# A pre-norm decoder on 8 cores: the end of its first cross attention in another order, key tiles added on VectorE for the softmax sums, and more dummy matmuls

## The chip, the cores and the metric

The kernel is one launch on the 8 cores of a Trainium2 chip. Every core runs the same program on its own data, with no transfer between cores. The metric is the device time of the slowest core in microseconds; it was 101.7 us in the median of 3 runs (100.14 to 102.04).

## What is computed

Six residual steps in a row on a stream of 4 x 256 x 128, each after a layer norm; softmax attention over the 256 keys of a context is the part that the change touches. Cut to that:

```python
def _L0_xattn_ref(x, y, Wq, bq, Wk, bk, Wv, bv, Wo, bo):
    ...                                     # 8 heads of 16; y has 96 columns
    scores = jnp.einsum('bhqd,bhkd->bhqk', q, k) / math.sqrt(D_HEAD)
    attn = jax.nn.softmax(scores, axis=-1)
    out = jnp.einsum('bhqk,bhkd->bhqd', attn, v)
    return out.transpose(0, 2, 1, 3).reshape(B, S, D_EMBED) @ Wo.T + bo

x = x + _L0_attn_ref(_layernorm(x), ...)    # stage A: windowed attention
x = x + _L0_xattn_ref(_layernorm(x), ctx_768, ...)   # stage B: cross attention, 8 heads
x = x + _L0_ffn_ref(_layernorm(x), ...)     # stage C: 16 experts, top 2, and a shared one
x = x + _L1_attn_ref(_layernorm(x), ...)    # stage D: retention
x = x + _L1_xattn_ref(_layernorm(x), ctx_768, ...)   # stage E: cross attention, 16 heads
x = x + _L1_ffn_ref(_layernorm(x), ...)     # stage F: 8 experts, top 2
return x
```

## The kernel before

Two cores share one of the four sequences. Stages A to D hold all 256 positions on both (two tiles of 128), stages E and F only the core's own 128. All is float32 in SBUF but the dummy operand. Five engine programs run side by side and meet through semaphores; the order on every engine is that of one list, `PLAN`, whose entries are "stage.step" and from which each engine takes the steps that it has a function for. So each engine works strictly in the list's order, and a wait holds back all that stands behind it.

The end of stage B, which the change is about, works so. The scores of all 8 heads are made twice, first with queries on the partitions to find each query's maximum (`scores_max`, L527, and `maxima` on VectorE, L1008), then with keys on the partitions (`scores_exp`, L565) from queries that hold the maximum as one more column (`shift_queries` L540, `queries_shifted` on ScalarE L823 and on VectorE L996). Round 0 of that is query tile 0, round 1 is query tile 1. ScalarE takes exponentials of two banks at a time (`exponentials`, L831): instruction k of four writes `pT[:, 2k:2k+2, :]`, in which each row of 512 columns is (key tile 0: two heads, key tile 1: two heads). For each k, TensorE then multiplies a [128 keys x 32] operand with those exponentials, once of ones for the sums (`cross_sums`, step "den") and once of the values (`cross_values`, step "pv"); both go through `cross_part` (L586), 8 matmuls of 128 columns each, 4 for each key tile. In the profile each float32 matmul is two records. The results of k = 0 and 1 (query tile 0) gather in banks 5 and 4, of k = 2 and 3 in banks 1 and 0. VectorE takes the reciprocal of the sums (L1026) and multiplies (L1030) for a tile (`normalise`, step "on", two steps for each tile), TensorE projects it (`project_out`, L606), VectorE adds it to the stream (`residual`, L960), and the norm of stage C follows: statistics (L936, L942), a power on GpSimd (L387), the scaling (L946), a transpose on TensorE (L461).

`keep_busy` (L468) issues dummy matmuls of 128x512 in bfloat16 with an operand of zeros: "B.busy.7.9" is nine of them into bank 7. They wait only for that operand, and nothing reads what they write. Stage E has the same attention over 16 heads (scores L530, shift L546, scores again L568, L586), with a clip on VectorE (L1014, L1020) and a single query tile. Stage F has gate and up products (L661), VectorE and GpSimd work on them (L1108, L440, L1088), then a transpose (L711), a copy (L857) and the down projection (L703).

Of the kernel before, what the change touches and what calls it, by code (L numbers as in the profile page):

```python
# [9 lines left out]
ALU = mybir.AluOpType  # L10
# [6 lines left out]
P = 128  # L17
# [4 lines left out]
NT = SEQ // P  # L22
# [35 lines left out]
PAIRS = 4  # L58
# [6 lines left out]
COUNTS = {}  # L65
for names, per in [
        ("xt0 xnT0", dict.fromkeys("ABCDEF", 1)),
        ("ve rs xn", {"A": 2, "B": 2, "C": 2, "D": 2, "E": 1, "F": 1}),
        ("xt1 xnT1", dict.fromkeys("ABCD", 1)),
        ("x", {"A": 2, "B": 2, "C": 2, "D": 1, "E": 1}),  # L70
        ("y", {"A": 2, "B": 2, "D": 1, "E": 1}),
        ("xr", dict.fromkeys("ABE", 1)),
        ("q", {"A": 1, "B": 2, "D": 2, "E": 1}),
        ("k", {"A": 1}),
        ("pn pt pts", {"A": NW}),
        ("v", dict.fromkeys("AD", 1)),
# [49 lines left out]
for name in """  # L126
    B.clear B.clear A.busy.7.9 A.stats A.aggr A.stats A.aggr A.root A.root A.xn A.xn A.turn A.xnT A.busy.2.1 A.turn A.xnT1
    A.busy.2.1 A.bias A.qz A.qkv A.kz A.scores A.max A.max A.max A.vs B.kp B.kv E.kv A.exp A.share A.share A.share A.share A.share
    A.share B.lift B.lift A.turn_p A.pT A.pT A.pT A.o A.oT B.kz E.lift A.y A.y E.kp E.kz A.sum A.sum B.stats B.stats B.aggr
    B.busy.1.4 B.root B.aggr B.root E.lift B.xn B.xn E.lift B.bias B.turn B.xnT B.turn B.xnT1 B.q E.lift B.busy.1.2 B.qzA B.qzV B.s1  # L130
    B.s1 B.mx E.kx B.s1 B.mx B.mt B.busy.6.2 B.qdA B.mx B.s2 B.p B.mx B.mt B.qdV B.p B.den B.s2 B.p B.pv B.den B.on B.pv B.den B.p
    B.on B.pv B.den B.clear B.y B.sum C.stats B.pv B.on B.on B.sel C.aggr B.y B.sum C.busy.6.7 C.root C.stats C.aggr C.root C.xn
    C.xn C.turn C.xnT C.turn C.xnT1 C.lg C.route C.gu C.th C.gu C.busy.5.2 C.route C.pl C.gu C.th C.ga C.pick C.h C.pick C.pick
    C.weigh C.gu C.z C.th C.ga C.weigh C.h C.busy.5.2 C.gu C.cw3 C.cw3 C.cw3 C.cw3 C.cw3 C.th C.ga C.h C.gu C.th C.ga C.h C.th C.cwt
    C.cwT C.ga C.h C.gu C.cb C.cb C.ga C.h C.th C.gu C.cwh C.cwh C.z C.z C.cb C.ga C.th C.cwh C.z C.h C.cwh C.gu C.z C.ga C.th C.cb
    C.cwh C.z C.h C.cwh C.z C.ga C.cwh C.h C.z C.cwh C.z C.sum C.sum D.busy.1.8 D.stats D.aggr D.stats D.root D.aggr D.root D.xn
    D.xn D.turn D.xnT D.turn D.xnT1 D.qkv D.lift D.lift D.vp D.lift D.vs D.lift D.s1 D.lift D.s1 D.sm D.st D.stA D.sm0 D.ub D.mask
    D.mask D.mask D.ownx D.ownx D.o D.busy.3.2 D.o D.o D.o D.st2 D.o D.busy.3.3 D.st2 D.st2 D.st2 D.owno D.owno D.av D.busy.3.5 D.gv
    D.gv D.gv D.gr D.gv D.norm D.y D.sum E.busy.3.8 E.stats E.aggr E.root E.bias E.xn E.turn E.xnT E.q E.busy.3.2 E.qzA E.qzA E.s1
    E.s1 E.mx E.s1 E.mx E.cl E.mt E.busy.4.3 E.qdA E.s2 E.mx E.p E.mx E.cl E.mt E.busy.1.2 E.qdV E.s2 E.p E.pc E.den E.p E.pv E.pc  # L140
    E.den E.pv E.p E.pc E.den E.pv E.pc E.den E.pv E.on E.on E.busy.4.3 E.y E.sum F.busy.3.9 F.stats F.aggr F.root F.xn F.turn F.xnT
    F.lg F.gu F.busy.5.1 F.gu F.route F.route F.pl F.pick F.pick F.pick F.weigh F.weigh F.gw F.gw F.tu F.th F.gw F.gw F.tu
    F.busy.6.3 F.h F.th F.ht F.h F.ht F.z F.hT F.z F.out F.hT
""".split():
# [15 lines left out]
def bass_decoder_kernel(nc, x, ctxT, rows, wctx, packs, out):  # L160
    with ExitStack() as ctx:
        def sb(name, shape, dt=F32):
            return ctx.enter_context(nc.sbuf_tensor(name, shape, dt))
# [14 lines left out]
        for n, cols in enumerate(PACKS):  # L178
            t = sb(f"pack{n}", [P, sum(w for _, w in cols)])
# [274 lines left out]
        def _(pe):  # L454
# [115 lines left out]
                            if g % 2 and t == NT - 1 and T == (stage == "B"):  # L570
                                last.then_inc(sem("s2"), 1)

            def cross_part(stage, k, banks, lhs, name):

                ready = "p" if stage == "B" else "pc"
                pe.wait_ge(sem(ready), due(ready, stage, k + 1))
                if k == 0:
                    pe.wait_ge(sem("mx"), due("mx", stage))
                    pe.wait_ge(sem("qdV"), due("qdV", stage))
                w = k % 2  # L580
                pairs = PAIRS // COUNTS["o"][stage]
                slot = w if stage == "B" else k
                for t in range(NT):
                    for c in range(QUADS):
                        n = 2 * k + c // 2
                        last = mm(ps[32 * c:32 * c + 32, banks[stage][k // pairs], 0:P], lhs(HEADS[stage] // QUADS * c + slot, slot, t),  # L586
                                  pT[:, n, (2 * t + c % 2) * P:(2 * t + c % 2 + 1) * P],
                                  start=(k % pairs == 0 and t == 0), stop=(k % pairs == pairs - 1 and t == NT - 1), skip_group_check=True)
                if k % pairs == pairs - 1:
                    last.then_inc(sem(name), 1)  # L590

            def cross_sums(stage, k):

                if k == 0:
                    pe.wait_ge(sem("ones_set"), 32 // DB + 32 // DE)
                cross_part(stage, k, SUM_BANK, lambda h, j, t: ones[stage][:, j, :], "den")

            def cross_values(stage, k):

                if k == 0:  # L600
                    pe.wait_ge(sem("vs", stage), due("vs", stage))
                cross_part(stage, k, O_BANK, lambda h, j, t: v_st[stage][:, t, h, :], "o")

# [311 lines left out]
        def _(dve):  # L915
# [100 lines left out]
            def clip(stage, k):  # L1016
# [196 lines left out]
            def group_norm(stage, k):  # L1213
# [4 lines left out]
            todo = {"stats": norm_stats, "aggr": norm_moments, "xn": norm, "xnT1": turn_copy, "qzV": queries_copy, "qdV": queries_shifted,  # L1218
                    "mx": maxima, "cl": clamp, "on": normalise, "route": route, "pick": pick,
                    "weigh": weigh, "ga": gate, "h": hidden, "cwh": weigh_hidden, "gw": weigh_gate_up, "out": finish,  # L1220
                    "lift": cross_lift, "pc": clip, ("C", "sum"): experts_sum,
                    ("A", "qz"): window_queries, ("A", "max"): window_max, ("A", "share"): window_share,
                    ("D", "lift"): retention_lift, 
                    ("D", "mask"): causal, ("D", "ownx"): own_stream, ("D", "owno"): own_output,
# [109 lines left out]
```

## Time and profile before

| | us |
|---|---|
| median of 3 runs (lowest, highest) | 101.7 (100.14, 102.04) |
| the profiled execution, its own time | 100.98 |
| its span on the slowest core (core 4), first to last instruction | 98.9 |
| spans of the other cores | 97.7 to 98.6 |
| busy: TensorE, VectorE, ScalarE, GpSimd | 82.3, 57.9, 27.5, 20.1 |

The profile shows one core's span, cut in pieces by engine. What lies around the span (start and end of the launch) is 100.98 - 98.9 = 2.1 us here. TensorE's busy share of 83% holds 79 dummy matmuls, so it is no measure of how near the engine is to its limit; the chain of waits and the rows of single stages are what to read. "Granted clock" is the share of TensorE's 2.4 GHz that it was given, 1.0 or 0.5 (1.2 GHz).

### The profile page before, as it was taken

What the parts mean: (1) busy time and instruction counts of PE and PEld (TensorE: products, weight loads), DVE (VectorE), ACT (ScalarE), POOL (GpSimd) and SP (SyncE); (2) the same over time, 40 slices, a digit from 0 to 9 for tenths busy, and PEclk for the clock granted to TensorE, in tenths of its full rate; (3) what the DMA queues carried; (4) which work ended last, traced back from release to release, by engine and by line L of the source; (5) the groups of instructions that cost most, each with busy time, mean ns of one, the idle gap of its engine ahead of it and who ended that gap; (6) DMA issues with size and microseconds to landing.
All of it is one profiled execution on the core that took longest, in us unless ns stands there. A gap on an engine that the chain in (4) does not pass through costs nothing.

```text
span 98.9 us, 1957 instructions; the slowest of 8 cores (97.7 to 98.9 us)
## 1 busy us (share of the span) xinstructions
PE 82.3 (83%) x766; PEld 52.3 (53%) x766; DVE 57.9 (59%) x171; ACT 27.5 (28%) x67; POOL 20.1 (20%) x45
## 2 busy tenths in 40 slices
PE   5989976778799478999999699997687999998570
PEld 1248761464588338876886354534333458546250
DVE  1435946359505764978966389784139655644831
ACT  5116544102549012424110135000210277002320
POOL 7610209950000130130001204412200000020410
PEclk9999999999999999999999999999999589999999
DMA  2989999900000000000000000000000000000000
GB/s 51 170 217 236 343 310 323 372 38 0 7 7 0 0 0 7 0 0 0 0 0 0 0 3 0 7 0 0 0 0 0 3 0 7 7 0 0 0 0 27
DMA packets 1673, 5.28 MB, mean 53 GB/s; under 512 B 320, under 2 KB 928, under 8 KB 1536
## 3 DMA queue, kind: packets, MB, share of 16 engines
q1 hardware_dynamic: 1664, 5.15, 17.9%
q8 instruction: 6, 0.10, 0.4%
q14 instruction: 3, 0.02, 0.1%
HBM read 5.09 MB, written 0.07 MB: 52 GB/s over the span
## 4 chain that ended last, share of the span: by engine, by line
PE 57%; DVE 23%; issue 6%; POOL 5%; DMA 3%; ACT 3%; DVEq 0%; POOLq 0%
PE ps L658 8%; PE ps L586 7%; PE ps L468 5%; PE ps L695 5%; POOL rstd L387 4%; PE ps L568 3%; DMA first<-x_dram 3%; PE ps L606 3%; PE ps L461 2%; PE ps L527 2%; DVE xn L946 2%; PE ps L565 2%; PE ps L765 2%; PE ps L743 2%; DVE rden L1026 2%
## 5 line engine op out<-in xcount | busy, mean ns | idle before, releaser
L468 PE MATMUL ps<-idle_in 128*128 128x512 bf16 x79 | 22.7, 411 | 1.2 <-DVE idle_in L1227 1.2
L387 POOL TENSOR_TENSOR rstd<-mv,neghalf 128x1 f32<-128x1 f32 x10 | 5.4, 551 | 50.1 <-DVE mv L942 50.1
L468 PEld LDWEIGHTS ps<-idle_in 128*128 128x128 bf16 x79 | 8.0, 106 | 8.4 <-issue 2.5
L831 ACT ACTIVATE pT<-ps 128x1024 f32<-128x1024 f32 x8 | 7.8, 1022 | 5.2 <-PE ps L568 2.7
L658 PE MATMUL ps<-xnT,pack 128*128 128x256 f32 x36 | 9.0, 387 | 0.0
L793 ACT COPY xnT<-ps 128x128 f32<-128x128 f32 x6 | 1.6, 266 | 25.9 <-PE ps L461 25.9
L658 PEld LDWEIGHTS ps<-xnT,pack 128*128 128x128 f32 x36 | 6.5, 190 | 1.2 <-issue 0.2
L1008 DVE TENSOR_REDUCE shift_E<-ps 128x4 f32<-128x1024 f32 x4 | 4.7, 1220 | 3.3 <-PE ps L530 3.3
L849 ACT ACTIVATE th<-ps 128x256 f32<-128x256 f32 x9 | 3.5, 384 | 9.9 <-PE ps L658 9.4
L1008 DVE TENSOR_REDUCE shift_B<-ps 128x4 f32<-128x1024 f32 x4 | 4.6, 1219 | 1.5 <-PE ps L527 1.5
L695 PE MATMUL ps<-pack,hT 128*128 128x128 f32 x36 | 5.1, 283 | 0.0
L1026 DVE RECIPROCAL rden<-ps 128x128 f32<-128x128 f32 x3 | 2.9, 952 | 3.7 <-PE ps L586 3.7
L695 PEld LDWEIGHTS ps<-pack,hT 128*128 128x128 f32 x36 | 4.7, 191 | 0.6 <-DVE hT L1094 0.2
L606 PE MATMUL ps<-pack,oT 128*128 128x128 f32 x12 | 2.7, 318 | 2.8 <-DVE oT L1030 1.5
L461 PE MATMUL ps<-first,xn 128*128 128x128 f32 x10 | 3.2, 322 | 2.1 <-DVE xn L946 1.9
L1077 DVE SCALAR_TENSOR_TENSOR ga<-th,ps 128x256 f32<-128x256 f32 x9 | 3.7, 416 | 2.0 <-ACT th L849 2.0
L461 PEld LDWEIGHTS ps<-first,xn 128*128 128x128 f32 x10 | 1.4, 138 | 6.0 <-DVE xn L946 5.9
L606 PEld LDWEIGHTS ps<-pack,oT 128*128 128x128 f32 x12 | 1.7, 188 | 4.5 <-DVE oT L1030 2.3
L527 PE MATMUL ps<-kC_B,qC_B 32*128 32x256 f32 x32 | 3.1, 393 | 0.9 <-DVE shift_B L1008 0.6
L1082 DVE SCALAR_TENSOR_TENSOR hT<-ga,ps 128x256 f32<-128x256 f32 x9 | 3.8, 418 | 0.1
L1163 DVE TENSOR_TENSOR scm<-ps,pack 128x1024 f32<-128x1024 f32 x3 | 3.5, 1219 | 0.3 <-PE ps L743 0.3
L530 PE MATMUL ps<-kE,qC_E 32*128 32x512 f32 x16 | 3.1, 624 | 0.6 <-DVE shift_E L1008 0.6
(178 smaller groups left out, 145.7 us busy)
## 6 DMA issues: line engine op xcount, KB each, us to landing
pack<-pack_dram SPq DMA_DIRECT2D x1, 1736.0 KB, 11.8
pack<-pack_dram SPq DMA_DIRECT2D x1, 897.0 KB, 14.1
pack<-pack_dram SPq DMA_DIRECT2D x1, 772.0 KB, 15.1
pack<-pack_dram SPq DMA_DIRECT2D x2, 192.0 KB, 10.4
rows_sb<-rows_dram SPq DMA_DIRECT2D x1, 320.0 KB, 6.6
wctx_sb<-wctx_dram SPq DMA_DIRECT2D x1, 288.0 KB, 5.4
pack<-pack_dram SPq DMA_DIRECT2D x1, 257.5 KB, 4.2
first<-x_dram SPq DMA_DIRECT2D x1, 192.0 KB, 2.8
```

The costliest lines, as they stand in the source:

```text
L387: G.tensor_tensor(rstd[:, k:k + 1], mv[:, k, 1:2], neghalf[:, 0:1], ALU.pow).then_inc(sem("rs"), 1)
L461: tr(ps[:, T_BANK[stage][k], 0:P], xn[:, k, :], ident).then_inc(sem(f"xt{k}"), 1)
L468: mm(ps[:, bank, :], idle_in[:, 0:P], idle_in[:, :], start=True, stop=True)
L527: last = mm(ps[:, S1_BANK["B"][r][g], T * SEQ:(T + 1) * SEQ], qC["B"][row_tile(g), T, r * P:(r + 1) * P], kC["B"][row_tile(g), T, :], star ...
L586: last = mm(ps[32 * c:32 * c + 32, banks[stage][k // pairs], 0:P], lhs(HEADS[stage] // QUADS * c + slot, slot, t), pT[:, n, (2 * t + c % 2 ...
L606: mm(ps[:, Y_BANK[stage][k], 0:DM], oT[:, k * P:(k + 1) * P], W[f"{stage.lower()}_wo"], start=True, stop=True).then_inc(sem("y"), 1)
L658: last = mm(ps[:, k % 4, n * SEQ:(n + 1) * SEQ], lhs, xnT[:, :], start=True, stop=True)
L695: last = mm(ps[:, 7, t * DM:(t + 1) * DM], hT[:, k, t * P:(t + 1) * P], w, start=(k == 0 and t == 0), stop=(k == BLOCKS), skip_group_check ...
L831: A(pT[:, 2 * k:2 * k + 2, :], two_banks(*S2_BANK[stage][k]), ACT.Exp, scale=(DM // HEADS[stage]) ** -0.5).then_inc(sem("p"), 1)
L1008: V.tensor_reduce(o, scores, AX.X, ALU.max, negate=True).then_inc(sem("mx"), 1)
L1026: step_done(V.reciprocal(rden[:, u], ps[:, SUM_BANK[stage][u], 0:P]), "sums")
L1082: V.scalar_tensor_tensor(hT[:, k], ga[:, k % 2], 0.5, ps[:, k % 4, SEQ:2 * SEQ], ALU.mult, ALU.mult).then_inc(sem("h"), 1)
```

## The change

In stage B:

- VectorE adds the exponentials of the two key tiles for k = 0, 1 and 2 (new step "ks", `add_keys`): three additions of 128x512, from `pT` into the new buffer `kS`. The sums of these k then take 4 matmuls on `kS` in place of 8 on `pT`. k = 3 is as before, with 8.
- The steps at the end are in another order: the second round of scores stands ahead of every sum, both value steps of query tile 0 stand ahead of the sums, the last sums stand ahead of the last values. On VectorE both tiles are normalised before the first one is added to the stream.
- One dummy matmul stands ahead of the second round of scores and one between the two projections.
- The waits of `cross_part` move to `cross_sums` and `cross_values`; `cross_sums` waits for "ks" (k < 3), or for the last exponentials (k = 3).

In stage E two dummy matmuls stand behind the last scores for the maxima, ahead of the first shift. In stage F the last group of dummies has six in place of three. Nothing else moves.

```diff
+        ("ks", {"B": PAIRS - 1}),
...
-    B.s1 B.mx E.kx B.s1 B.mx B.mt B.busy.6.2 B.qdA B.mx B.s2 B.p B.mx B.mt B.qdV B.p B.den B.s2 B.p B.pv B.den B.on B.pv B.den B.p
-    B.on B.pv B.den B.clear B.y B.sum C.stats B.pv B.on B.on B.sel C.aggr B.y B.sum C.busy.6.7 C.root C.stats C.aggr C.root C.xn
...
+    B.s1 B.mx E.kx B.s1 B.mx B.mt B.busy.6.2 B.qdA B.mx B.s2 B.p B.mx B.mt B.busy.4.1 B.qdV B.p B.s2 B.ks B.ks B.pv B.pv B.den B.den
+    B.p B.ks B.on B.p B.on B.pv B.den B.den B.pv B.on B.clear B.y B.busy.7.1 B.on B.sum C.stats B.sel C.aggr B.y B.sum C.busy.6.7
...
+    E.busy.3.2 E.qzA E.qzA E.s1 E.s1 E.mx E.s1 E.mx E.busy.3.2 E.cl E.mt E.busy.4.3 E.qdA E.s2 E.mx E.p E.mx E.cl E.mt E.busy.1.2
...
-    F.busy.6.3 F.h F.th F.ht F.h F.ht F.z F.hT F.z F.out F.hT
...
+    F.gw F.tu F.th F.gw F.gw F.tu F.busy.6.6 F.h F.th F.ht F.h F.ht F.z F.hT F.z F.out F.hT
...
+        kS = sb("kS", [P, 2 * (PAIRS - 1), 2 * P])
...
+            def cross_part(stage, k, banks, lhs, name, added=False):
+
+                pairs = PAIRS // COUNTS["o"][stage]
+                slot = k % 2 if stage == "B" else k
+                for t in range(1 if added else NT):
+                    for c in range(QUADS):
+                        n = 2 * k + c // 2
+                        p = kS[:, n, c % 2 * P:(c % 2 + 1) * P] if added else pT[:, n, (2 * t + c % 2) * P:(2 * t + c % 2 + 1) * P]
+                        last = mm(ps[32 * c:32 * c + 32, banks[stage][k // pairs], 0:P], lhs(HEADS[stage] // QUADS * c + slot, slot, t), p,
+                                  start=(k % pairs == 0 and t == 0), stop=(k % pairs == pairs - 1 and t == (0 if added else NT - 1)),
+                                  skip_group_check=True)
+                if k % pairs == pairs - 1:
+                    last.then_inc(sem(name), 1)
+
+            def cross_sums(stage, k):
+
+                if k == 0:
+                    pe.wait_ge(sem("mx"), due("mx", stage))
+                    pe.wait_ge(sem("qdV"), due("qdV", stage))
+                    pe.wait_ge(sem("ones_set"), 32 // DB + 32 // DE)
+                added = stage == "B" and k < PAIRS - 1
+                if added:
+                    pe.wait_ge(sem("ks"), due("ks", stage, k + 1))
+                else:
+                    ready = "p" if stage == "B" else "pc"
+                    pe.wait_ge(sem(ready), due(ready, stage))
+                cross_part(stage, k, SUM_BANK, lambda h, j, t: ones[stage][:, j, :], "den", added)
...
+            def add_keys(stage, k):
+
+                dve.wait_ge(sem("p"), due("p", "B", k + 1))
+                V.tensor_tensor(kS[:, 2 * k:2 * k + 2, :], pT[:, 2 * k:2 * k + 2, 0:2 * P], pT[:, 2 * k:2 * k + 2, 2 * P:4 * P],
+                                ALU.add).then_inc(sem("ks"), 1)
```

One effect of the new `cross_sums` is in stage E: there each sums step now waits for all four clips ("pc" complete) where it waited for its own, k + 1.

TensorE at the end of stage B, before. `vb` is the value operand, `ones_b` that of ones; L540 is the second shift, L565 the second round of scores, L606 the projections.

```order
L540 MATMUL ps<-first,shift_B 128x128 x2
L586 MATMUL ps<-pT,ones_b 32x128 x8
L565 MATMUL ps<-qS_B,kC_B 128x128 x16
L586 MATMUL ps<-pT,vb 32x128 x8
L586 MATMUL ps<-pT,ones_b 32x128 x8
L586 MATMUL ps<-pT,vb 32x128 x8
L586 MATMUL ps<-pT,ones_b 32x128 x8
L586 MATMUL ps<-pT,vb 32x128 x8
L586 MATMUL ps<-pT,ones_b 32x128 x8
L606 MATMUL ps<-pack,oT 128x128
L586 MATMUL ps<-pT,vb 32x128 x8
L606 MATMUL ps<-pack,oT 128x128
```

The same place in the changed kernel, where `cross_part` is L583 and the projections are L615:

```order
L542 MATMUL ps<-first,shift_B 128x128 x2
L470 MATMUL ps<-idle_in 128x512
L567 MATMUL ps<-qS_B,kC_B 128x128 x16
L583 MATMUL ps<-pT,vb 32x128 x16
L583 MATMUL ps<-kS,ones_b 32x128 x8
L583 MATMUL ps<-pT,vb 32x128 x8
L583 MATMUL ps<-kS,ones_b 32x128 x4
L583 MATMUL ps<-pT,ones_b 32x128 x8
L583 MATMUL ps<-pT,vb 32x128 x8
L615 MATMUL ps<-pack,oT 128x128
L470 MATMUL ps<-idle_in 128x512
L615 MATMUL ps<-pack,oT 128x128
```

No sums stand ahead of the second round of scores any more, sums are 20 matmuls in place of 32, and the last values no longer stand between the projections.

VectorE from the shifted queries of round 1 to the statistics of stage C, before:

```order
L996 TENSOR_SCALAR qS_B<-ps,pack 128x128 x2
L1026 RECIPROCAL rden<-ps 128x128
L1030 TENSOR_TENSOR oT<-ps,rden 128x128
L960 TENSOR_TENSOR xs<-ps,xr 128x128
L936 BN_STATS stats<-xs 128x6
L1026 RECIPROCAL rden<-ps 128x128
L1030 TENSOR_TENSOR oT<-ps,rden 128x128
L942 BN_AGGR mv<-stats 128x2
L960 TENSOR_TENSOR xs<-ps,xr 128x128
```

And in the changed kernel:

```order
L1005 TENSOR_SCALAR qS_B<-ps,pack 128x128 x2
L1034 TENSOR_TENSOR kS<-pT 128x512 x3
L1041 RECIPROCAL rden<-ps 128x128
L1045 TENSOR_TENSOR oT<-ps,rden 128x128
L1041 RECIPROCAL rden<-ps 128x128
L1045 TENSOR_TENSOR oT<-ps,rden 128x128
L969 TENSOR_TENSOR xs<-ps,xr 128x128
L945 BN_STATS stats<-xs 128x6
L951 BN_AGGR mv<-stats 128x2
L969 TENSOR_TENSOR xs<-ps,xr 128x128
```

The three additions stand ahead of the first reciprocal, and the second reciprocal no longer stands behind the first tile's residual, which waits for a projection.

TensorE in stage E, before, from the last scores for the maxima to the first sums and values (L530, and L568 for the second scores; `ones_e` and `ve` are the operands of ones and of values):

```order
L530 MATMUL ps<-kE,qC_E 128x512 x8
L546 MATMUL ps<-first,shift_E 128x128
L468 MATMUL ps<-idle_in 128x512 x3
L568 MATMUL ps<-qS_E,kC_E 128x256 x8
L546 MATMUL ps<-first,shift_E 128x128
L468 MATMUL ps<-idle_in 128x512 x2
L568 MATMUL ps<-qS_E,kC_E 128x256 x8
L586 MATMUL ps<-pT,ones_e 32x128 x8
L586 MATMUL ps<-pT,ve 32x128 x8
```

And in the changed kernel:

```order
L532 MATMUL ps<-kE,qC_E 128x512 x8
L470 MATMUL ps<-idle_in 128x512 x2
L548 MATMUL ps<-first,shift_E 128x128
L470 MATMUL ps<-idle_in 128x512 x3
L570 MATMUL ps<-qS_E,kC_E 128x256 x8
L548 MATMUL ps<-first,shift_E 128x128
L470 MATMUL ps<-idle_in 128x512 x2
L570 MATMUL ps<-qS_E,kC_E 128x256 x8
L583 MATMUL ps<-pT,ones_e 32x128 x8
L583 MATMUL ps<-pT,ve 32x128 x8
```

The order gains the two dummies alone; after it, sums and values alternate as before, four of each. What also differs is the value that the first sums wait for: "pc" at 4 in the changed kernel, at 1 before.

## Rows read from the trace of the kernel before

**Rows 1.** Spans and granted clock of two cores: core, span, mean granted clock.
```profile
core 3: 98.3 us, clock 1.000
core 4: 98.9 us, clock 0.983
```

**Rows 2.** Chain that ended last, core 4: start us, us, what.
```profile
29.05 2.76 PE ps L586 x96
```

**Rows 3.** Timeline of TensorE, core 4, stage B: start us, us, engine, line, operation, [idle before].
```profile
27.30 0.65 PE L586 MATMUL ps<-pT,ones_b 128*32 128x128 f32 x16 [0.79 <-DVE qS_B L996]
27.88 1.17 PE L565 MATMUL ps<-qS_B,kC_B 32*128 32x128 f32 x32
```

**Rows 4.** Timeline of ScalarE, core 4, stage B: third and fourth exponentials.
```profile
29.08 1.94 ACT L831 ACTIVATE pT<-ps 128x1024 f32<-128x1024 f32 x2 [1.24 <-PE ps L565]
...
30.00 1.02 ACT L831 ACTIVATE pT<-ps 128x1024 f32<-128x1024 f32 x1
```

**Rows 5.** Timeline of VectorE, core 4, from the last shifted queries to stage C.
```profile
26.55 0.61 DVE L996 TENSOR_SCALAR qS_B<-ps,pack 128x128 f32<-128x128 f32 x2 [1.14 <-PE ps L540]
30.13 0.96 DVE L1026 RECIPROCAL rden<-ps 128x128 f32<-128x128 f32 x1 [2.97 <-PE ps L586]
...
32.59 0.29 DVE L936 BATCH_NORM_STATS2 stats<-xs 128x6 f32<-128x128 f32 x1
32.80 0.94 DVE L1026 RECIPROCAL rden<-ps 128x128 f32<-128x128 f32 x1
33.77 0.29 DVE L1030 TENSOR_TENSOR oT<-ps,rden 128x128 f32<-128x128 f32 x1
...
34.64 0.29 DVE L960 TENSOR_TENSOR xs<-ps,xr 128x128 f32<-128x128 f32 x1 [0.47 <-PE ps L606]
...
35.30 0.21 DVE L942 BATCH_NORM_AGGREGATE mv<-stats 128x2 f32<-128x12 f32 x1
35.42 0.29 DVE L946 TENSOR_SCALAR xn<-xs,mv,rstd 128x128 f32<-128x128 f32 x1
```

**Rows 6.** Groups by line and shape, core 4: xcount | busy us, mean ns | idle before.
```profile
L1163 DVE TENSOR_TENSOR scm<-ps,pack 128x1024 f32<-128x1024 f32 x3 | 3.5, 1219 | 0.3 <-PE ps L743 0.3
...
L1020 DVE TENSOR_SCALAR pT<-pT 128x1024 f32<-128x1024 f32 x4 | 2.8, 692 | 1.3 <-ACT pT L831 1.3
...
L1151 DVE TENSOR_TENSOR qTd<-ps,pack 128x512 f32<-128x512 f32 x2 | 1.3, 686 | 0.0
```

**Rows 7.** Timeline of VectorE, core 4: the fourth clip of stage E.
```profile
83.86 0.69 DVE L1020 TENSOR_SCALAR pT<-pT 128x1024 f32<-128x1024 f32 x1 [0.22 <-ACT pT L831]
```

**Rows 8.** Timeline of TensorE, core 4, stage E: first shift, second scores, sums.
```profile
75.91 0.46 PE L546 MATMUL ps<-first,shift_E 128*128 128x128 f32 x2 [0.30 <-DVE shift_E L1014]
...
80.72 1.15 PE L568 MATMUL ps<-qS_E,kC_E 32*128 32x256 f32 x16 [0.19 <-DVE qS_E L992]
81.79 0.64 PE L586 MATMUL ps<-pT,ones_e 128*32 128x128 f32 x16
...
82.69 0.62 PE L586 MATMUL ps<-pT,ones_e 128*32 128x128 f32 x16
...
84.61 0.64 PE L586 MATMUL ps<-pT,ones_e 128*32 128x128 f32 x16
```

**Rows 9.** Stretch 76.5 to 79.9 us: length, busy by engine, clock, DMA; core 4.
```profile
76.50:79.90 3.40, 3.40 (x21) 1.77 (x20) 1.70 (x3) 1.18 (x3) 0.00 (x0) 0.50 0.01 2
```

**Rows 10.** The same stretch on core 3.
```profile
76.50:79.90 3.40, 2.88 (x25) 1.40 (x24) 2.58 (x5) 1.89 (x4) 0.00 (x0) 1.00 0.01 2
```

**Rows 11.** Timeline of TensorE, core 7, end of stage F: transposes, down projections.
```profile
93.39 0.77 PE L711 MATMUL ps<-first,hF 128*128 128x128 f32 x4 [1.61 <-DVE hF L1088]
94.30 1.99 PE L703 MATMUL ps<-pack,hTF 128*128 128x128 f32 x8
```

**Rows 12.** The same on core 3, with the dummies ahead of it.
```profile
91.46 0.81 PE L468 MATMUL ps<-idle_in 128*128 128x512 bf16 x3
...
94.80 1.16 PE L703 MATMUL ps<-pack,hTF 128*128 128x128 f32 x8
```

More of the change, by code:

```diff
@@ L130 @@
     B.busy.1.4 B.root B.aggr B.root E.lift B.xn B.xn E.lift B.bias B.turn B.xnT B.turn B.xnT1 B.q E.lift B.busy.1.2 B.qzA B.qzV B.s1
-    B.s1 B.mx E.kx B.s1 B.mx B.mt B.busy.6.2 B.qdA B.mx B.s2 B.p B.mx B.mt B.qdV B.p B.den B.s2 B.p B.pv B.den B.on B.pv B.den B.p
-    B.on B.pv B.den B.clear B.y B.sum C.stats B.pv B.on B.on B.sel C.aggr B.y B.sum C.busy.6.7 C.root C.stats C.aggr C.root C.xn
-    C.xn C.turn C.xnT C.turn C.xnT1 C.lg C.route C.gu C.th C.gu C.busy.5.2 C.route C.pl C.gu C.th C.ga C.pick C.h C.pick C.pick
@@ L134 @@
[L134 to L141, printed above, removed]
@@ L142 @@
-    F.lg F.gu F.busy.5.1 F.gu F.route F.route F.pl F.pick F.pick F.pick F.weigh F.weigh F.gw F.gw F.tu F.th F.gw F.gw F.tu
-    F.busy.6.3 F.h F.th F.ht F.h F.ht F.z F.hT F.z F.out F.hT
+    B.s1 B.mx E.kx B.s1 B.mx B.mt B.busy.6.2 B.qdA B.mx B.s2 B.p B.mx B.mt B.busy.4.1 B.qdV B.p B.s2 B.ks B.ks B.pv B.pv B.den B.den
+    B.p B.ks B.on B.p B.on B.pv B.den B.den B.pv B.on B.clear B.y B.busy.7.1 B.on B.sum C.stats B.sel C.aggr B.y B.sum C.busy.6.7
+    C.root C.stats C.aggr C.root C.xn C.xn C.turn C.xnT C.turn C.xnT1 C.lg C.route C.gu C.th C.gu C.busy.5.2 C.route C.pl C.gu C.th
@@ new lines @@
+    C.ga C.pick C.h C.pick C.pick C.weigh C.gu C.z C.th C.ga C.weigh C.h C.busy.5.2 C.gu C.cw3 C.cw3 C.cw3 C.cw3 C.cw3 C.th C.ga C.h
+    C.gu C.th C.ga C.h C.th C.cwt C.cwT C.ga C.h C.gu C.cb C.cb C.ga C.h C.th C.gu C.cwh C.cwh C.z C.z C.cb C.ga C.th C.cwh C.z C.h
+    C.cwh C.gu C.z C.ga C.th C.cb C.cwh C.z C.h C.cwh C.z C.ga C.cwh C.h C.z C.cwh C.z C.sum C.sum D.busy.1.8 D.stats D.aggr D.stats
+    D.root D.aggr D.root D.xn D.xn D.turn D.xnT D.turn D.xnT1 D.qkv D.lift D.lift D.vp D.lift D.vs D.lift D.s1 D.lift D.s1 D.sm D.st
@@ new lines @@
+    D.stA D.sm0 D.ub D.mask D.mask D.mask D.ownx D.ownx D.o D.busy.3.2 D.o D.o D.o D.st2 D.o D.busy.3.3 D.st2 D.st2 D.st2 D.owno
+    D.owno D.av D.busy.3.5 D.gv D.gv D.gv D.gr D.gv D.norm D.y D.sum E.busy.3.8 E.stats E.aggr E.root E.bias E.xn E.turn E.xnT E.q
+    E.busy.3.2 E.qzA E.qzA E.s1 E.s1 E.mx E.s1 E.mx E.busy.3.2 E.cl E.mt E.busy.4.3 E.qdA E.s2 E.mx E.p E.mx E.cl E.mt E.busy.1.2
+    E.qdV E.s2 E.p E.pc E.den E.p E.pv E.pc E.den E.pv E.p E.pc E.den E.pv E.pc E.den E.pv E.on E.on E.busy.4.3 E.y E.sum F.busy.3.9
@@ L144 @@
+    F.stats F.aggr F.root F.xn F.turn F.xnT F.lg F.gu F.busy.5.1 F.gu F.route F.route F.pl F.pick F.pick F.pick F.weigh F.weigh F.gw
+    F.gw F.tu F.th F.gw F.gw F.tu F.busy.6.6 F.h F.th F.ht F.h F.ht F.z F.hT F.z F.out F.hT
 """.split():
@@ L571, in scores_exp, with cross_values @@
                                 last.then_inc(sem("s2"), 1)
-            def cross_part(stage, k, banks, lhs, name):
+            def cross_part(stage, k, banks, lhs, name, added=False):
[22 more added lines that the diff above has]
+                cross_part(stage, k, SUM_BANK, lambda h, j, t: ones[stage][:, j, :], "den", added)
+            def cross_values(stage, k):
                 ready = "p" if stage == "B" else "pc"
@@ L579, in cross_part @@
                     pe.wait_ge(sem("qdV"), due("qdV", stage))
[L580 to L600, printed above, removed]
                     pe.wait_ge(sem("vs", stage), due("vs", stage))
@@ L1220, in _ @@
                     "weigh": weigh, "ga": gate, "h": hidden, "cwh": weigh_hidden, "gw": weigh_gate_up, "out": finish,
-                    "lift": cross_lift, "pc": clip, ("C", "sum"): experts_sum,
+                    "lift": cross_lift, "pc": clip, "ks": add_keys, ("C", "sum"): experts_sum,
                     ("A", "qz"): window_queries, ("A", "max"): window_max, ("A", "share"): window_share,
```

## The prediction

> **What bounds the kernel now.** I read four views in turn. The spans by core come first: the slowest core, 4, ran 98.9 us at a mean clock of 0.983, core 3 ran 98.3 us at 1.000 [rows 1]. So the cores do the same work and part of their difference is TensorE's clock. Second, the chain of waits. It passes through every stage and rests on no transfer once the inputs are in; in stage B it goes through 96 records of sums and values in one block of 2.76 us [rows 2]. Third, the timelines of single engines at the places that are edited. Fourth, the busy time and clock of stretches on several cores. What the reader is to see is that the program is one long dependency: a delay anywhere on the chain moves everything behind it by as much, and idle time off it costs nothing.
>
> The sum is made against the profiled execution: 100.98 us, a span of 98.9 and 2.1 around it. The median of the runs shown is 0.7 above it.
>
> **Stage B.** The sums of k = 0 stood ahead of the second round of scores and began at 27.30, when VectorE's shifted queries were there; the scores followed at 27.88 [rows 3]. Without them the scores start at 27.30, 0.58 earlier. The new dummy ahead of them fills TensorE's wait for those queries (0.79 us idle in [rows 3]; a dummy is 0.27 at most, three in 0.81 [rows 12]) and costs nothing. The third exponentials then start at 28.50 in place of 29.08 and, at 1.02 each, end at 29.52, the fourth at 30.44 in place of 31.02 [rows 4].
>
> The additions: VectorE ended the shifted queries at 27.16 and then idled 2.97 us [rows 5], so two of three additions lie in idle time. The third waits for the third exponentials, 29.52. Its price is not in the trace. The nearest row is an addition's sibling of the same shape, 128x512 in float32, at 686 ns [rows 6]. The bounds are 1.22 us (1024 elements, two inputs) and 0.35 us (half of the 692 ns of 1024 elements with one input, SBUF to SBUF) [rows 6]. I take 0.69, with the next instruction 0.60 behind its start, as the pair of 512 shows: 1.3 us busy for two that overlap a little. The Trainium skill (VectorE: DVE Perf Modes, "The perf-mode tier table") keeps a float32 tensor_tensor at one element a cycle and lets only one-input instructions take two; by it 0.69 is right, and by the cheaper row the sum below would be 0.3 lower. No row here has such an addition with both inputs in SBUF.
>
> So the first reciprocal starts at 29.56 + 0.60 = 30.16, where it was 30.13 [rows 5]. A multiply follows a reciprocal by 0.97 (32.80 to 33.77) and an independent instruction a short one by 0.21 (32.59 to 32.80) [rows 5]. The first multiply is at 31.13, the second reciprocal at 31.34, the second multiply at 32.31, where it was 33.77. That reciprocal needs the last sums: TensorE has the scores until 28.4, then at 0.44 to 0.45 for 8 matmuls two value steps (29.3), 8 sum matmuls (29.7), the third values (30.15), four sum matmuls when the third addition is there (30.3 to 30.5) and eight more after the fourth exponentials, to 30.95; so it is ready in time, with 0.2 to spare. Gain at the second multiply: 1.46. From there the first tile's residual, statistics and aggregate (0.21 + 0.33 + 0.33 behind each other) stand ahead of the second residual, which came 0.87 behind the multiply [rows 5] and now comes 0.99 behind it, since an aggregate holds the next instruction for 0.12 (35.30 to 35.42) [rows 5]. So stage C starts 1.46 - 0.12 = **1.3 us earlier**; with the bounds of the addition 0.8 to 1.6. The dummy between the projections lies in a wait of 0.8 us for the second multiply.
>
> **Stage E, the wait.** This is the term that turns the sum. `cross_sums` now waits, in stage E and for k = 0 already, for all four clips. The fourth runs from 83.86 to 84.55 [rows 7]. Before, the first sums started at 81.79, the fourth at 84.61, just when that clip was done [rows 8]. Behind the waiting instruction on TensorE stand all eight steps of sums and values, and before the fourth sums there are six of them. They were hidden in ScalarE's and VectorE's time for exponentials and clips, and are now laid end to end behind it. Two steps take 82.69 - 81.79 = 0.90 [rows 8], so six take 2.7, or 2.6 at the pace of the block in [rows 2] (2.76 for six, less its tail). The fourth sums start at 84.6 + 2.65 in place of 84.6: **2.65 us later**, and the reciprocal, the projection and stage F with them. The clips don't wait for sums, so nothing gives it back. All at 2.4 GHz.
>
> **Stage E, the clock.** The second scores end at 81.87 [rows 8] and TensorE then has nothing until 84.6: 2.7 us idle. In this kernel the clock fell twice after much shorter gaps: on core 4 it was 0.50 (1.2 GHz) from 76.5 to 79.9, where core 3, in the same step, kept 1.00 [rows 9, 10]; on core 7 at the end, behind an idle of 1.61 us, where 8 records took 1.99 us as against 1.16 on core 3 [rows 11, 12]. So I expect it to fall on most cores here. What follows the gap is 3.5 us of matmuls with no one else to wait for, most of them on the path, so a drop as long as the one shown (3.4 us) costs up to 1.7 us, less if it begins within the gap: 1.0 to 1.7, and I take **1.5 us** for the core that ends last.
>
> **The dummies.** The two in stage E, at most 0.54 together, lie where TensorE idled 0.30 us for the clamp on VectorE [rows 8]; with the overlap of the last scores' records they fit, or make the shift 0.2 late, which I leave out. They should take away the drop at 76.5 on core 4 [rows 9]. The three more in stage F, at most 0.81, fit into the 1.61 us idle and make the drop at the end rarer, up to 1.99 - 1.16 = 0.8 us on a core [rows 11, 12]. The slowest core without drops is then core 3: 98.3, as measured, or 0.6 under the span of 98.9 [rows 1].
>
> **The sum.** 98.9 - 0.6 - 1.3 + 2.65 + 1.5 = 101.15, and with 2.1 around it 103.2 us. The median stands 0.7 above the profiled time, part of which is such drops on other cores; I add 0.1 and say **103.3 us**.
>
> **Rivals.**
> - *The clock holds over the gap in stage E.* Core 3 held it at 76.5 [rows 10], so a gap need not cost; but none there is near 2.7 us. Time 103.2 - 1.5 = 101.7. The Trainium skill (TensorE: Matmul & The Clock Gate, "Why this matters for your kernels") blames falls on idle gaps over a certain length, and this gap stays a little under it; by that rule this rival holds. The falls behind short gaps in [rows 9, 11] speak against it. Chance 0.10.
> - *The low clock lasts two stretches, or falls again,* so that shorter steps behind it run slow too: another 1.7, 104.9. For it: dummies at half speed then delay the projection. Against: in [rows 9] it came back after 3.4 us of steady work. Chance 0.13.
> - *The additions are dear or late* (1.22 each, or the sums of k = 3 late): a gain of 0.8 or less in stage B, 103.8 to 104.6. Chance 0.10.
> - *Faster: the wait in stage E is hidden.* It decides if the fourth clip were done when the first sums can start; it would have to end 2.7 us before where it does [rows 7, 8]. Then B's gain and the dummies stand alone: 98.9 - 0.6 - 1.3 + 2.1 = 99.1 us. Chance 0.04.
>
> **How the numbers follow.** My forecast has 0.63, and its own range is 102.4 to 104.2. From 101.8 to 104.4 holds it, part of the clock rival, most of the third and the lower edge of the second: 0.8. A measurement can tell some 2% from no change, so slower means above 103.7. That is a quarter of the forecast (0.16), nearly all of the second rival (0.12) and most of the third (0.08): 0.36. Faster, under 99.7, is the fourth alone: 0.04. The rest, 0.60, is within 2%.
>
> **What would show it.** The second round of scores in stage B starts 0.14 us behind the shifted queries; three additions of 0.69 us, the third at 3.0 us behind the first shifted query's start; the second multiply 1.4 to 1.5 us nearer to that start. In stage E: TensorE idle for about 2.7 us behind the second scores, released by the fourth clip; all eight steps in a row behind it; a granted clock of 0.5 on most cores there. Stage F's end at 1.0 more often. I am wrong if the first sums of stage E start before the last clip, if they run at full clock on all cores, or if the first reciprocal of stage B starts later than 30.5.

## The result and the profile after

| | before | after |
|---|---|---|
| median, us (lowest to highest) | 101.33 (100.14 to 102.04), 4 runs | 103.9 (103.69 to 104.12), 4 runs |
| ratio, 95% interval | 1 | 1.029 (1.0248 to 1.0331) |
| profiled execution, us | 100.98, span 98.9 | 103.75, span 101.6 |

The change makes the kernel 2.9% slower. The forecast was 103.3 us and the time lies in its range (101.8 to 104.4), but on the side of "slower", to which it gave 0.36, and not of "within 2%", to which it gave 0.60. The ratios here and below leave out executions more than 1.5% above the fastest of their kernel, as the one of 102.04 us, so they can differ from those of the medians (2.5% here).

Spans and mean granted clock of the cores after, which answer to [rows 1]:

```profile
core 0: 100.4 us, clock 0.983
core 1: 98.7 us, clock 1.000
core 2: 101.6 us, clock 0.965
core 3: 100.6 us, clock 0.980
...
core 6: 101.3 us, clock 0.983
core 7: 101.1 us, clock 0.983
```

Before, too, just one core kept the full clock, core 3; the other seven had mean clocks of 0.978 to 0.988, but the slowest span was only 0.6 us above that of core 3. After, the one core with the full clock is 2.9 us ahead of the slowest. What is new is what a low clock costs, not how many cores have one. In all four executions of the changed kernel the slowest core had 0.964 or 0.965. The page of the slowest core, 2, says where: the line of TensorE's clock over 40 slices of 2.54 us, and two of its costliest groups.

```profile
PEclk9999999999999999999999999999999955799999
...
L583 PE MATMUL ps<-pT,ones_e 128*32 128x128 f32 x64 | 4.3, 411 | 2.8 <-DVE pT L1029 2.8
L1041 DVE RECIPROCAL rden<-ps 128x128 f32<-128x128 f32 x3 | 2.9, 952 | 6.3 <-PE ps L583 6.3
```

The fives begin in the slice at 81.3 us. The sums of stage E waited 2.8 us for the clips, and VectorE then waited 6.3 us for the sums. TensorE there, from the second scores to the projection (this answers to [rows 8]; start us, us, engine, line, operation, idle before it):

```profile
77.94 1.15 PE L570 MATMUL ps<-qS_E,kC_E 32*128 32x256 f32 x16 [0.35 <-ACT pT L840]
81.92 1.08 PE L583 MATMUL ps<-pT,ones_e 128*32 128x128 f32 x16 [2.84 <-DVE pT L1029]
...
87.01 0.99 PE L583 MATMUL ps<-pT,ones_e 128*32 128x128 f32 x16
87.81 0.63 PE L583 MATMUL ps<-pT,ve 128*32 128x128 f32 x16
...
97.28 0.77 PE L720 MATMUL ps<-first,hF 128*128 128x128 f32 x4 [0.96 <-DVE hF L1103]
98.19 1.16 PE L712 MATMUL ps<-pack,hTF 128*128 128x128 f32 x8
```

And the granted clock of that stretch on core 2 (from:to; us, then busy time of PE, PEld, DVE, ACT and POOL, then the clock):

```profile
80.90:84.30 3.40, 2.38 (x48) 2.41 (x52) 0.69 (x1) 0.14 (x1) 0.00 (x0) 0.50 0.02 5
84.30:87.70 3.40, 3.40 (x72) 3.40 (x67) 0.00 (x0) 0.00 (x0) 0.00 (x0) 0.50 0.00 0
87.70:92.00 4.30, 3.91 (x38) 1.92 (x31) 2.39 (x6) 0.00 (x0) 0.55 (x1) 1.00 0.02 4
```

The clock was at 0.50, that is 1.2 GHz, for 6.8 us, from within the gap until nearly the end of the block, though TensorE was busy in all of the second half. Core 1 ran the same block at 1.00 throughout:

```profile
81.82 0.65 PE L583 MATMUL ps<-pT,ones_e 128*32 128x128 f32 x16 [2.83 <-DVE pT L1029]
...
84.44 0.65 PE L583 MATMUL ps<-pT,ones_e 128*32 128x128 f32 x16
```

The reciprocal that waits for the block, on core 1:

```profile
85.14 0.96 DVE L1041 RECIPROCAL rden<-ps 128x128 f32<-128x128 f32 x1 [3.47 <-PE ps L583]
```

and on core 2:

```profile
88.06 0.96 DVE L1041 RECIPROCAL rden<-ps 128x128 f32<-128x128 f32 x1 [6.29 <-PE ps L583]
```

From the first sums to the fourth sums core 1 took 2.62 us, and to the reciprocal 3.32; core 2 took 6.14 (81.92 to 88.06) and core 3, 4.99 (81.98 to 86.97), with this reciprocal:

```profile
86.97 0.96 DVE L1041 RECIPROCAL rden<-ps 128x128 f32<-128x128 f32 x1 [5.13 <-PE ps L583]
```

So the low clock cost 2.82 us on core 2 and 1.67 on core 3. On the other five cores it cost 1.3 to 1.7.

Stage B on core 2, first the second round of scores on TensorE:

```profile
26.90 1.17 PE L567 MATMUL ps<-qS_B,kC_B 32*128 32x128 f32 x32 [0.75 <-DVE qS_B L1005]
```

and VectorE from the shifted queries, which answers to [rows 5]:

```profile
26.19 0.61 DVE L1005 TENSOR_SCALAR qS_B<-ps,pack 128x128 f32<-128x128 f32 x2 [1.14 <-PE ps L542]
26.72 1.49 DVE L1034 TENSOR_TENSOR kS<-pT 128x512 f32<-128x512 f32 x2
29.16 0.69 DVE L1034 TENSOR_TENSOR kS<-pT 128x512 f32<-128x512 f32 x1 [0.95 <-ACT pT L840]
29.77 0.95 DVE L1041 RECIPROCAL rden<-ps 128x128 f32<-128x128 f32 x1
30.75 0.29 DVE L1045 TENSOR_TENSOR oT<-ps,rden 128x128 f32<-128x128 f32 x1
30.96 0.95 DVE L1041 RECIPROCAL rden<-ps 128x128 f32<-128x128 f32 x1
31.94 0.29 DVE L1045 TENSOR_TENSOR oT<-ps,rden 128x128 f32<-128x128 f32 x1
...
32.92 0.25 DVE L969 TENSOR_TENSOR xs<-ps,xr 128x128 f32<-128x128 f32 x1
```

An addition takes 0.69 us and holds the next instruction for 0.61. The second multiply starts 5.75 us behind the first shifted query, against 33.77 - 26.55 = 7.22 before: 1.47 us nearer.

### The profile page after: what moved, and what is told of

The parts are those of the page before. It is cut to its first block, busy times and chain, and to the rows that moved or that the text cites. A ratio compares the mean times of both kernels' runs of the same rounds, so it can differ in the third digit from the quotient of the medians.

```text
span 101.6 us, 1918 instructions; the slowest of 8 cores (98.7 to 101.6 us)
## 1 busy us (share of the span) xinstructions
PE 82.9 (82%) x741; PEld 54.7 (54%) x749; DVE 59.5 (59%) x174; ACT 27.3 (27%) x67; POOL 20.2 (20%) x45
## 3 DMA queue, kind: packets, MB, share of 16 engines
HBM read 5.09 MB, written 0.07 MB: 51 GB/s over the span
## 4 chain that ended last, share of the span: by engine, by line
PE 58%; DVE 21%; ACT 8%; issue 6%; POOL 5%; DVEq 0%; POOLq 0%
PE ps L470 9%; PE ps L667 8%; PE ps L583 6%; PE ps L704 4%; ACT pT L840 4%; POOL rstd L389 3%; DVE rden L1041 3%; PE ps L567 2%; PE ps L529 2%; PE ps L570 2%; PE ps L532 2%; PE ps L774 2%; PE ps L463 2%; DVE xn L955 2%; PE ps L615 2%
## 5 line engine op out<-in xcount | busy, mean ns | idle before, releaser
L470 PEld LDWEIGHTS ps<-idle_in 128*128 128x128 bf16 x86 | 8.5, 105 | 9.5 <-issue 3.3
L583 PE MATMUL ps<-pT,ones_e 128*32 128x128 f32 x64 | 4.3, 411 | 2.8 <-DVE pT L1029 2.8
L583 PEld LDWEIGHTS ps<-pT,ones_e 128*32 128x32 f32 x64 | 3.2, 170 | 3.2 <-issue 3.2
L615 PE MATMUL ps<-pack,oT 128*128 128x128 f32 x12 | 2.7, 318 | 2.2 <-DVE oT L1045 0.9
L583 PE MATMUL ps<-pT,ve 128*32 128x128 f32 x64 | 4.0, 382 | 0.0
```

Source lines behind the costliest of these rows:

```text
L470: mm(ps[:, bank, :], idle_in[:, 0:P], idle_in[:, :], start=True, stop=True)
L615: mm(ps[:, Y_BANK[stage][k], 0:DM], oT[:, k * P:(k + 1) * P], W[f"{stage.lower()}_wo"], start=True, stop=True).then_inc(sem("y"), 1)
```

## The experiments

**The wait and the clock in stage E, and the dummies.** Four kernels, 3 rounds, beside 19 runs of the kernel before (101.1 us).

*e1_own_wait*: the changed kernel, where each sums step waits for its own clip again.

```diff
-                    pe.wait_ge(sem(ready), due(ready, stage))
+                    pe.wait_ge(sem(ready), due(ready, stage, k + 1))
```

> The changed kernel, in which each sums step of stage E waits for its own clip again (k + 1). Theory (the wait for all four clips costs 2.65 us, and the idle it makes costs 1.5 to 2.8 us more through TensorE's clock): 99.0 to 99.7 us, TensorE's first sums of stage E 1 us behind the second scores, granted clock 1.0 there on all cores. Rival (the loss lies in stage B or in the dummies of stages E and F): 102.5 to 103.9 us. Rival (the wait costs, the clock does not): the wait gives back 2.65, so 101.2 us.

Measured: 99.03 us (98.9 to 99.16), ratio 0.980 (0.974 to 0.986). Nothing but this number in a wait stands between 103.9 and 99.03. Stage E on its slowest core, 5 (span 97.0):

```profile
78.76 1.15 PE L570 MATMUL ps<-qS_E,kC_E 32*128 32x256 f32 x16 [0.35 <-ACT pT L840]
79.84 0.65 PE L583 MATMUL ps<-pT,ones_e 128*32 128x128 f32 x16
...
82.66 0.64 PE L583 MATMUL ps<-pT,ones_e 128*32 128x128 f32 x16
```

The first sums follow the scores with no gap, and the fourth start 2.82 us behind the first, just when the fourth clip is there. The clock was 0.999 or 1.000 on all cores of the profiled execution.

*e2_wait_alone*: the kernel before, with nothing but the later wait in stage E (in `cross_part`, for the sums).

```diff
-                    pe.wait_ge(sem(ready), due(ready, stage, k + 1))
+                    pe.wait_ge(sem(ready), due(ready, stage, None if stage == "E" and name == "den" else k + 1))
```

> The kernel before, with nothing but the wait of stage E's first sums set to all four clips. Theory: 101.3 + 2.65 + 0.9 (a drop of the clock at the new gap in place of the lesser ones before) = 104.9 us, between 104.3 and 105.6, so slower than the full change by what its other parts gain. Rival (the wait is harmless by itself): 101.3 us. Rival (wait without clock): 104.0 us.

Measured: 104.62 us (103.89 to 106.17), ratio 1.031 (1.022 to 1.041). All eight cores of the profiled execution had a mean clock of 0.981 to 0.983. Stage E on core 1, TensorE and then the reciprocal:

```profile
83.66 0.65 PE L586 MATMUL ps<-pT,ones_e 128*32 128x128 f32 x16 [2.79 <-issue]
...
85.17 1.16 PE L586 MATMUL ps<-pT,ve 128*32 128x128 f32 x16
86.03 1.16 PE L586 MATMUL ps<-pT,ones_e 128*32 128x128 f32 x16
...
88.65 0.96 DVE L1026 RECIPROCAL rden<-ps 128x128 f32<-128x128 f32 x1 [5.09 <-PE ps L586]
```

Here the first two steps still ran at 0.65 and later ones at 1.16, so on this core the clock fell behind the gap, where on core 2 above it fell within it. And it did not fall there on every core. On core 0 the reciprocal waited only 3.42 us:

```profile
87.19 0.96 DVE L1026 RECIPROCAL rden<-ps 128x128 f32<-128x128 f32 x1 [3.42 <-PE ps L586]
```

Cores 0, 6 and 7 ran this block at full clock behind the same 2.79 us of idle; their low clock came earlier, around the first shift of stage E, where this kernel lacks the two dummies of the changed one. The other five lost 1.67 us each (5.09 - 3.42) here. In time alone the interval of the ratio (103.3 to 105.2 us) holds both the 104.9 and the 104.0 of the rival without a clock; it is the rows that show the clock. The wait alone gives the slowdown, without anything of stage B.

*e3_gap_filled*: the changed kernel with 12 dummies in the gap, behind the last scores.

```diff
-    E.qdV E.s2 E.p E.pc E.den ...
+    E.qdV E.s2 E.busy.1.12 E.p E.pc E.den ...
```

> The changed kernel with twelve more dummy matmuls in stage E, between the second scores and the sums, where TensorE idles 2.84 us; 12 x 0.21 = 2.6 us, so they fit. The wait for all four clips stays. Theory: the clock stays at 1.0 and only the wait's 2.65 us is left: 101.7 us, between 101.3 and 102.3. Rival (all of the loss is the wait itself): 103.9 us, with a clock that changes nothing. Rival (the dummies delay the sums): above 103.9.

Measured: 101.68 us (101.46 to 102.84, 10 runs), ratio 1.006 (1.003 to 1.010). TensorE on core 7:

```profile
79.65 2.76 PE L470 MATMUL ps<-idle_in 128*128 128x512 bf16 x12
82.56 0.65 PE L583 MATMUL ps<-pT,ones_e 128*32 128x128 f32 x16
...
85.17 0.65 PE L583 MATMUL ps<-pT,ones_e 128*32 128x128 f32 x16
```

The wait is still there: the first sums start 0.15 us behind the end of the fourth clip, as on core 2 above, so the dummies don't delay them. The block behind it now runs at full clock everywhere: the reciprocal waits 3.47 or 3.48 us on all eight cores, as on core 1 of the changed kernel. So this run separates the two: of the 4.9 us between the changed kernel and e1_own_wait, 103.9 - 101.68 = 2.2 are the clock and 101.68 - 99.03 = 2.65 the wait itself. The first number compares kernels run at different times; by the ratios, 1.029 and 1.006, the clock is 2.3% of the time before.

*e4_dummies_alone*: the kernel before, with the two dummies of stage E and six in stage F in place of three.

```diff
-    E.s1 E.mx E.s1 E.mx E.cl ...
+    E.s1 E.mx E.s1 E.mx E.busy.3.2 E.cl ...
-    F.busy.6.3 F.h F.th ...
+    F.busy.6.6 F.h F.th ...
```

> The kernel before with the two dummies of stage E and the three more of stage F alone. Theory: no low clock at the first shift of stage E on any core and less of it at the end of stage F; 100.5 to 101.0 us against 101.3. Rival (they hold nothing and fit into idle time): 101.3. Rival (they delay the shift): 101.5.

Measured: 100.21 us (99.95 to 101.6), ratio 0.991 (0.988 to 0.995), the clock 0.998 to 1.000 on all cores and spans of 97.2 to 98.1. The dummies bring 0.9 us, since the slowest core no longer has a drop.

**Stage B, part by part.** Four kernels, 5 rounds, beside 16 runs of before (101.19 us). Each is e1_own_wait with one thing changed.

*e5_stage_b_alone*: without the dummies of stages E and F.

```diff
-    ... E.s1 E.mx E.busy.3.2 E.cl ...
+    ... E.s1 E.mx E.cl ...
-    ... F.busy.6.6 F.h ...
+    ... F.busy.6.3 F.h ...
```

> The stage B part alone, with each sums step of stage E waiting for its own clip, and stages E and F with the dummies of before. Theory: the second multiply of stage B 5.8 us behind the first shifted queries (7.2 before), 1.3 us off the time, and the low clock in stages E and F as before: 99.8 us against 101.1, ratio 0.987. Rival (a part of B's gain is lost between its end and the last instruction): 100.4 or more.

Measured: 99.78 us (99.69 to 100.48), ratio 0.989 (0.986 to 0.992). So stage B alone brings 1.1% (0.8 to 1.4): 1.1 us by the ratio, 1.4 by the two medians. Core 5, the slowest of the profiled run, had the drop in stage E that the two dummies are there for, and a second, smaller one at the end of stage F:

```profile
75.00 0.73 PE L548 MATMUL ps<-first,shift_E 128*128 128x128 f32 x2 [0.30 <-DVE shift_E L1023]
75.53 1.49 PE L470 MATMUL ps<-idle_in 128*128 128x512 bf16 x3
76.94 1.87 PE L570 MATMUL ps<-qS_E,kC_E 32*128 32x256 f32 x16
```

Three dummies took 1.49 us, where they take 0.81 in e1_own_wait, and the scores 1.87 in place of 1.15.

*e6_order_no_adds*: the new order, but no additions; the sums are 32 matmuls on `pT`.

```diff
-                added = stage == "B" and k < PAIRS - 1
+                added = False
```

(and "ks" is no step of VectorE's).

> As the kernel with its own waits and all dummies (99.0 us, ratio 0.980), but without the additions: all sums of stage B take 8 matmuls on the exponentials, in the new order. Theory: the last sums are ready at about 31.7 on the clock of the old profile in place of 31.1 and the second reciprocal waits for them, 0.4 us later than with the additions: 99.4 us, ratio 0.984. Rival (the additions are what makes the gain): 1.3 us later, 100.3. Rival (they are worth nothing): 99.0.

Measured: 99.5 us (99.23 to 100.36 in six runs, 108.2 in a seventh), ratio 0.987 (0.983 to 0.992). VectorE on core 7:

```profile
26.96 0.61 DVE L1005 TENSOR_SCALAR qS_B<-ps,pack 128x128 f32<-128x128 f32 x2 [1.14 <-PE ps L542]
...
33.10 0.29 DVE L1045 TENSOR_TENSOR oT<-ps,rden 128x128 f32<-128x128 f32 x1
```

The second multiply is 6.14 us behind the first shifted query, as against 5.75 with the additions: they are worth 0.39 us of the 1.47.

*e7_old_vector_order*: the additions and the early scores, but the second tile is normalised behind the first tile's residual, as in the kernel before.

```diff
-    ... B.pv B.on B.clear B.y B.busy.7.1 B.on B.sum C.stats B.sel ...
+    ... B.pv B.clear B.y B.busy.7.1 B.sum C.stats B.on B.on B.sel ...
```

> As the kernel with its own waits and all dummies (99.0 us, ratio 0.980), but VectorE does the first tile's residual and statistics ahead of the second tile's reciprocal, as before. Theory: the reciprocal stands behind the first projection again, 1.18 us later, and 0.12 comes back: 1.06 us slower, 100.1 us, ratio 0.990; so the order on VectorE is most of the 1.3. Rival (the earlier scores and fewer sums make the gain): 99.2.

Measured: 100.94 us (99.65 to 102.1, 12 runs), ratio 0.997 (0.994 to 1.001). That misses the 100.1 expected. The order itself costs what was expected: on core 5 the second multiply is at 33.23, 6.98 behind the first shifted query at 26.25, or 1.23 later than in e1_own_wait. What I had not thought of is in TensorE's timeline:

```profile
31.52 0.38 PE L470 MATMUL ps<-idle_in 128*128 128x512 bf16 x1
33.57 0.54 PE L615 MATMUL ps<-pack,oT 128*128 128x128 f32 x2 [1.68 <-DVE oT L1045]
33.90 3.19 PE L470 MATMUL ps<-idle_in 128*128 128x512 bf16 x7
```

and in the clock of two stretches of the same core:

```profile
33.90:37.30 3.40, 3.40 (x11) 1.33 (x8) 1.35 (x5) 0.00 (x0) 0.93 (x2) 0.50 0.00 0
37.30:40.70 3.40, 2.93 (x17) 2.34 (x16) 1.77 (x11) 1.43 (x7) 0.00 (x0) 1.00 0.00 0
```

The wait between the projections is 1.68 us, where it is 0.45 in e1_own_wait on the same core. Behind it the clock fell, and seven dummies took 3.19 us in place of 1.67. In that execution one core of eight did so; it ran 98.4 us and the others 97.1 to 97.7. Over the twelve executions there is one in which no core had a mean clock under 0.997, and it is the fastest, 99.65 us; in each of the others one to three cores were at 0.983 or less.

*e8_no_f_dummies*: three dummies in stage F, as before.

```diff
-    ... F.tu F.busy.6.6 F.h ...
+    ... F.tu F.busy.6.3 F.h ...
```

> As the kernel with its own waits and all dummies, but three dummies in stage F's last group, as before, in place of six. Theory: low clock in the last two us on about half of the cores, which costs up to 0.8 us on one of them: 99.5 us, ratio 0.984. Rival (the three more do nothing): 99.0.

Measured: 99.29 us (98.81 to 99.56), ratio 0.984 (0.980 to 0.987). The interval overlaps that of e1_own_wait, so in the time these three matmuls can't be told from nothing. In the profile they can: on two cores the last matmuls took longer than 1.16 us, 1.31 on core 5 and 1.79 on core 6. Core 6 (span 96.6, clock 0.980), to hold against core 2's last two rows in the result:

```profile
91.47 0.77 PE L720 MATMUL ps<-first,hF 128*128 128x128 f32 x4 [1.61 <-DVE hF L1103]
92.39 1.79 PE L712 MATMUL ps<-pack,hTF 128*128 128x128 f32 x8
```

It idled 1.61 us and then took 1.79 for its last matmuls, where core 2 after the change idled 0.96 and took 1.16. Core 6 wasn't the slowest of this execution, but in four of the six the slowest core had a mean clock of 0.977 to 0.979, where every core of e1_own_wait was at 0.996 or more.

**Was it the clock in e7?** Two kernels, 5 rounds, beside 11 runs of before (101.12 us).

*e9_old_order_filled*: e7_old_vector_order with seven dummies between the projections in place of one.

```diff
-    ... B.y B.busy.7.1 B.sum C.stats B.on B.on ...
+    ... B.y B.busy.7.7 B.sum C.stats B.on B.on ...
```

> As e7 (own waits in stage E, VectorE's old order at the end of stage B), with seven dummies in place of one between the two projections of stage B, in TensorE's 1.68 us of idle there. Theory (e7's loss over the kernel with its own waits, 1.9 us, is 1.1 of order and the rest a low clock behind that idle): 100.1 us, granted clock 1.0 on all cores between 30 and 40 us. Rival (the clock has no part in it): 100.9 us. Rival (seven dummies delay the second projection): above 100.9.

Measured: 99.93 us (99.68 to 100.06), ratio 0.987 (0.983 to 0.991). Core 5, the slowest, at full clock:

```profile
31.99 1.67 PE L470 MATMUL ps<-idle_in 128*128 128x512 bf16 x7
34.05 0.49 PE L615 MATMUL ps<-pack,oT 128*128 128x128 f32 x2 [0.38 <-DVE oT L1045]
34.38 1.67 PE L470 MATMUL ps<-idle_in 128*128 128x512 bf16 x7
```

Six more dummies that compute nothing take 1.0 us off e7, and the spread goes from 2.45 us (12 runs) to 0.38 (6 runs). The two ran on different chips, with the kernel before at 101.19 and 101.12 beside them, and their ratios (0.997 and 0.987) give the same. So e7's miss was the clock.

*e10_own_wait_again*: e1_own_wait, beside it.

> The kernel with its own waits once more, on the same chip as e9: 99.0 us, ratio 0.980. Theory: 1.1 us under e9. Rival: 1.9 us under e9.

Measured: 98.92 us (98.62 to 99.21), ratio 0.976 (0.972 to 0.980): 1.01 under e9_old_order_filled, which is the price of VectorE's order with the clock held in both. It is the fastest version here: 2.4% under the kernel before, and about 5% under the changed one (0.976 as against 1.029).

## Why the prediction was right and where it missed

**Stage B** came as worked out. Core 2's scores started 0.10 us behind the shifted queries (forecast 0.14); an addition took 0.69 and held the next for 0.61 (0.69 and 0.60); the third started 2.97 behind the first shifted query (3.0); the second multiply gained 1.47 (1.46). The second residual followed the multiply by 0.98 (0.99). The Trainium skill (VectorE: DVE Perf Modes, "The perf-mode tier table") keeps a float32 tensor_tensor at one element a cycle, and the trace agrees: 0.69 us for 512 elements with both inputs in SBUF, as long as the one-input clip takes for 1024 [rows 6]. The term was 1.3 us; the runs give 1.2 (e4 to e1, 100.21 to 99.03) and 1.1 to 1.4 (e5_stage_b_alone). What the forecast did not say is how it divides: with VectorE's old order 1.0 is lost (e10 to e9), without the additions 0.4 to 0.5 (e6). No run took back the earlier scores or the two dummies of stage B alone, so their share is not shown, and the two losses need not add up to the gain.

**The wait in stage E** was forecast at 2.65 us and measured at 2.65 in time (e3_gap_filled against e1_own_wait), and at 2.62 from first to fourth sums on core 1. TensorE idled 2.84 us (2.7), released by the fourth clip, with eight steps in a row behind it.

**The dummies** fitted. The low clock at the first shift and at the end is gone on all cores after, and alone they bring 0.9 us (0.5 to 1.2%), where the sum had 0.6 for the drops. The two in stage E delay the first shift by 0.1 at most.

**The clock in stage E is the term that was mis-sized.** The sum has "1.0 to 1.7, and I take 1.5 us for the core that ends last". In time it was 2.2 us (103.9 to 101.68 with the gap filled). The working took one drop of 3.4 us, as [rows 9] had shown. Six cores had just that and lost 1.3 to 1.7 us, so for one fall the range was right; the 1.5 lay inside it, but core 6, second slowest with a span of 101.3, lost 1.67. Core 2 had two such stretches back to back and lost 2.82, and the slowest core sets the time. In the profiled execution this made its span only 0.3 us longer than core 6's, since its sums had started 0.7 us earlier; over the four executions the slowest core, at 0.964 or 0.965, lay 0.3 to 1.5 us behind the slowest of those at 0.979 or more. The second stretch is the mechanism of the second rival ("the low clock lasts two stretches"), though its argument against itself, that in [rows 9] the clock came back after 3.4 us of steady work, failed: on core 2 it stayed low through a stretch in which TensorE was busy all the time. Without its clock term the sum gives 101.7 us, and e3_gap_filled ran 101.68. Some of that closeness is luck: the dummies brought 0.9 us in place of 0.6, while the kernel before ran 101.1 beside these runs and not 100.98, and stage B gave 1.2 and not 1.3.

**The chances** missed by that same term. The forecast of 103.3 was 0.4 us under the bound of 103.7; with 2.2 for the clock it would have been 104.0 and over it. The value was taken for a typical core when the metric is the slowest of eight, each of which can fall into the worse case. The upper end of the working's own range, plus a weight for the second rival, was the better value for a maximum.

**The rival that the clock holds** named the Trainium skill (TensorE: Matmul & The Clock Gate, "Why this matters for your kernels"), by whose rule an idle gap of this length is still allowed. The trace disagrees: after 2.84 us idle seven cores of eight fell, in e2 five of eight after 2.79, and in e7 one after 1.68.

## What to carry to other kernels

When a helper's waits are moved to a new place, read the value that each caller now waits for: here one lost argument in a wait cost 4.9 us, more than everything else in the change brought. A wait on TensorE was paid twice here, once in what was queued behind it and again in the clock at which that queue then ran, and the second part could be bought back with matmuls that compute nothing. Where the time is that of the slowest of eight cores, size a random cost by its bad case, not by its usual one.

## What was not expected of the hardware

- A low clock lasted 6.8 us, though TensorE was busy in all of its second half: on core 2, 0.50 from 80.9 to 87.7 us, with 3.40 us busy of 3.40 from 84.3 on.
- The same program and the same gap give unlike results. After an idle of 2.83 us core 1 kept 1.00, core 3 lost 1.67 us and core 2 lost 2.82. In e2 three cores of eight kept 1.00 behind 2.79 us. Why some cores are spared stays open.
- VectorE's order also bore on TensorE's clock. With 0.45 us between the projections TensorE kept its clock (e1), with 1.68 it fell on one core (e7), and filling that wait with seven dummies took 1.0 us off the median (e9).
